# Pairwise-field products: the load of the next tile's x asked for inside a tile instead of at its head

## The chip, the cores and the metric

One core of one Trainium2 chip. The metric is the time of one execution on the device in microseconds (us), median of three runs. All trace times below count from the start of the profiled span.

## The reference, cut to what matters

```
PAIRS = all (i, j) with i < j of 32 fields            # 496 pairs
v_i = x[:, PAIRS[:, 0], :]                            # x: 4096 x 32 x 64, float32
v_j = x[:, PAIRS[:, 1], :]
proj = einsum('bpe,pfe->bpf', v_i, W)                 # W: 496 x 64 x 64
y = proj * v_j                                        # 4096 x 496 x 64
```

Every pair of fields multiplies the first field's 64 numbers by a 64x64 matrix of its own and then, element by element, by the second field's 64 numbers. The output is 520 MB, the input x 33.6 MB, the weights 8.4 MB.

## The kernel before, in words

The batch is cut into 32 tiles of 128 rows; a tile's x is 128 x 2048 (1 MB, 8 KB in each partition). The weights w stay in SBUF. x is held in two buffers (x_rows, L110), and turned copies of x in one (x_turned, L111), since a matmul needs the 64 numbers of a field on partitions.

A tile is worked off in 21 steps of two units each, 42 units in all (L37 to L53); a unit is up to 1024 output columns. For a unit, TensorE (PE) multiplies into one of four PSUM slots (L247 for even fields, L255 for odd ones), VectorE (DVE) multiplies the slot by x_rows into a place of the stage (L293) and counts `unit_done` up by one (L296). Units 0 to 31 are fields 0 to 15, in pairs of steps; units 32 to 41 are the short fields at the end.

The output of a tile goes out in seven stores (L67), here k0 to k6, each asked for by SyncE (SP) when the last unit that it needs is done (L162 to L165). k0 is fields 0 to 3 (unit 8 done), k1 fields 4 to 7 (unit 16 done), k5 fields 20 to 23, k6 fields 24 to 30. In each partition a store writes one contiguous row. The stage has six places: k0 to k5 have one each, and k6 goes into the place of k2 (L68), so that DVE, ahead of the first unit of k6 (unit 38 of 0 to 41), waits until the k2 of the same tile has landed (L291). Below, T is the moment of that landing, once a tile.

x is turned in two halves by eight transposes each (L209 to L214). The second half of a tile is turned ahead of step 6 of that tile; the first half of the next tile is turned ahead of step 18 (L59, L60, L262 to L268), behind a wait on the landing of the next tile's x (L266). ScalarE (ACT) copies each turned half from PSUM to x_turned (L187 to L191), and between these copies asks for the next tile's x (L184, L185, L193 to L201). Its instructions in a tile run in the order in which they are written: before the change, first the wait for the end of the tile before (L197) and the load (L198), then the copy of this tile's second half (L199), then that of the next tile's first half (L201). The buffer that the load fills is free once the tile before is done.

The stores go through the queue of SP, in order, and the loads of x through the queue of ACT; both use the same 16 DMA engines, of which each carries 8 of the 128 partitions of each transfer.

Of the kernel before, what the change touches and what calls it, by code (L numbers as in the profile page):

```python
# [52 lines left out]
UNITS = 2 * N  # L53
# [4 lines left out]

TURN_SECOND_BEFORE = 6  # L59
TURN_NEXT_BEFORE = 18  # L60
assert TURN_SECOND_BEFORE < FIRST_STEP_OF_GROUP[GROUPS // 2] <= TURN_NEXT_BEFORE
SLOTS = 4
RING_A_TILE = UNITS + 2
# [37 lines left out]
def build(nc, x, wt, out):  # L101
    with ExitStack() as ctx:  # L102
# [3 lines left out]
        def sem(name):  # L106
            return ctx.enter_context(nc.semaphore(name))
# [16 lines left out]
        unit_done = sem("unit_done")  # L124
# [4 lines left out]
        def over_tiles(engine, tile):  # L129
            tile(0, 0, True, False)  # L130
            with engine.Fori(0, (TILES - 2) // 2) as n:
                tile(2 * n + 1, 1, False, False)
                tile(2 * n + 2, 0, False, False)
            tile(TILES - 1, 1, False, True)

        def place_of(u):

            return u + (u // 2 >= TURN_SECOND_BEFORE) + (u // 2 >= TURN_NEXT_BEFORE)

        def slot_at(place):  # L140
            return slots[place % SLOTS]

        SECOND_PLACE = 2 * TURN_SECOND_BEFORE
        NEXT_PLACE = 2 * TURN_NEXT_BEFORE + 1
        FIRST_TURN_SLOT = slots[SLOTS - 1]
# [10 lines left out]
        def x_landings(t, buffer):  # L156
            return (t - buffer) * 8 + 16

        @block.sync
        def _(sp):  # L160
            def tile(t, buffer, first, last):
                for k in range(STORES):  # L162
                    sp.wait_ge(unit_done, t * UNITS + LAST_UNIT_OF_STORE[k] + 1)
                    a, n = STORE_START[k], STORE_COLS[k]
                    sp.dma_start(out[bass.ds(t * P, P), a:a + n], stage_of(k)).then_inc(stored[STORE_PLACE[k]], 16)  # L165

            for g in range(GROUPS):
                a, n = GROUP_START[g], GROUP_PAIRS[g] * EMBED
                sp.dma_start(w[:, a:a + n], wt[:, a:a + n]).then_inc(w_landed[g], 16)
            over_tiles(sp, tile)  # L170

            for place in range(PLACES):
                sp.wait_ge(stored[place], 16 * STORES_AT[place] * TILES)
# [8 lines left out]
        @block.scalar  # L182
        def _(act):
            def load_x(t, buffer):  # L184
                act.dma_start(x_rows[:, buffer, :], x[bass.ds(t * P, P), :]).then_inc(x_landed[buffer], 16)  # L185

            def evacuate_turned(count, half, slot):  # L187
                act.wait_ge(half_turned, count)
                a = half * GROUPS // 2
                nc.scalar.activation(x_turned[:, a:a + GROUPS // 2, :],  # L190
                                     slot[:, :].rearrange("p (g b) -> p g b", b=P), COPY).then_inc(x_turned_ready, 1)  # L191

            def tile(t, buffer, first, last):  # L193
                if not last:
                    if not first:

                        act.wait_ge(unit_done, t * UNITS)  # L197
                    load_x(t + 1, 1 - buffer)  # L198
                evacuate_turned(2 * t + 2, 1, slot_at(SECOND_PLACE))  # L199
                if not last:  # L200
                    evacuate_turned(2 * t + 3, 0, slot_at(NEXT_PLACE))  # L201

            load_x(0, 0)
            evacuate_turned(1, 0, FIRST_TURN_SLOT)
            over_tiles(act, tile)

        @block.tensor
        def _(pe):
            def turn(buffer, half, slot):  # L209
                for n in range(GROUPS // 2):  # L210
                    g = half * GROUPS // 2 + n
                    last = nc.tensor.transpose(slot[:, n * P:(n + 1) * P],  # L212
                                               x_rows[:, buffer, g * P:(g + 1) * P], identity[:, :])
                last.then_inc(half_turned, 1)  # L214
# [45 lines left out]
            def tile(t, buffer, first, last):  # L260
                for p in range(N):
                    if p == TURN_SECOND_BEFORE:  # L262
                        wait_for_slot(t, SECOND_PLACE, first, last)
                        turn(buffer, 1, slot_at(SECOND_PLACE))
                    if p == TURN_NEXT_BEFORE and not last:
                        pe.wait_ge(x_landed[1 - buffer], x_landings(t + 1, 1 - buffer))  # L266
# [54 lines left out]
```

## Time and profile before

| | |
|---|---|
| median of three runs | 1346.87 us (1346.84 to 1347.04) |
| the profiled execution's own time | 1346.77 us |
| its span in the trace | 1345.0 us |
| PE busy / DVE busy / ACT busy | 93% / 88% / 5% of the span |
| moved over the span | 562.16 MB, mean 418 GB/s |
| granted clock of TensorE, mean | 0.954 |

The span is 1.8 us shorter than the profiled execution's time; what lies around it is not in the trace. A busy PE is not PE at its peak, as matmuls are pipelined. In a view of stretches the share of the DMA engines counts the whole time of those packets that start in the stretch, so that it can be above 1 in a short one.

### The profile page before, as it was taken

The numbers are of one execution on the slowest core, as the hardware profiler recorded it, in microseconds if no ns is written. First come the engines' busy times: TensorE is split into PE (matmuls) and PEld (weight loads), VectorE is DVE, ScalarE is ACT, GpSimd is POOL, SyncE is SP. The second block draws the span as 40 slices with busy tenths as digits, with TensorE's granted clock in tenths as the row PEclk, the third lists the DMA queues.
The fourth block names the chain that finished last, engine by engine and source line by source line (L and its number), as shares of the span: only waits on it lengthen the run. The fifth ranks groups of instructions, "written<-read, shape, count | busy, mean of one in ns | idle before, by whom it ended". The sixth has DMA issues, their size and how long they took to land.

```text
span 1345.0 us, 15797 instructions
## 1 busy us (share of the span) xinstructions
PE 1254.7 (93%) x5376; PEld 693.9 (52%) x5376; DVE 1186.0 (88%) x1504; ACT 66.8 (5%) x65; POOL 0.7 (0%) x6
## 2 busy tenths in 40 slices
PE   7999999999999999999999999999999999999995
PEld 3455455555555554555555555545555555555553
DVE  5889989899898898889899898988889898989886
ACT  0000000000000000000000000000000000000000
POOL 0000000000000000000000000000000000000000
PEclk9999989899899999999999899999999898999998
DMA  9999999999999999999999999999999999999999
GB/s 396 420 431 428 429 406 418 419 425 419 420 419 416 430 419 416 417 416 414 430 414 411 420 415 433 426 413 416 425 422 419 401 417 430 407 430 425 415 395 397
DMA packets 39176, 562.16 MB, mean 418 GB/s; under 512 B 4480, under 2 KB 4864, under 8 KB 10496
## 3 DMA queue, kind: packets, MB, share of 16 engines
q1 hardware_dynamic: 34560, 528.50, 93.8%
q10 hardware_dynamic: 4608, 33.56, 5.9%
q8 instruction: 5, 0.08, 0.0%
q14 instruction: 3, 0.02, 0.0%
HBM read 41.94 MB, written 520.09 MB: 418 GB/s over the span
## 4 chain that ended last, share of the span: by engine, by line
PE 59%; DMA 32%; DVE 5%; issue 2%; SPq 0%; DVEq 0%; ACT 0%
DMA out<-stage 32%; PE slot L255 30%; PE slot L247 26%; DVE stage L293 5%; PE slot L212 3%; DMA x_rows<-x 1%; SPq L165 0%; ACT x_turned L190 0%; DVEq L291 0%; DVEq L102 0%
## 5 line engine op out<-in xcount | busy, mean ns | idle before, releaser
L293 DVE TENSOR_TENSOR stage<-slot,x_rows 128x512 f32<-128x512 f32 (+15 forms) x1504 | 1186.0, 854 | 148.0 <-PE slot L247 87.2
L247 PE MATMUL slot<-w,x_turned 64*128 64x512 f32 (+4 forms) x2560 | 1071.5, 554 | 67.4 <-DVE stage L293 66.3
L255 PE MATMUL slot<-w,x_turned 64*128 64x512 f32 (+3 forms) x2304 | 984.6, 562 | 0.6
L255 PEld LDWEIGHTS slot<-w,x_turned 64*128 64x128 f32 x2304 | 406.9, 194 | 360.5 <-DVE stage L293 220.7
L247 PEld LDWEIGHTS slot<-w,x_turned 64*128 64x128 f32 x2560 | 438.5, 193 | 254.1 <-DVE stage L293 176.9
L190 ACT ACTIVATE x_turned<-slot 128x1024 f32<-128x1024 f32 x64 | 65.5, 1024 | 1239.5 <-PE slot L212 1239.5
L212 PE MATMUL slot<-identity,x_rows 128*128 128x128 f32 x512 | 70.8, 282 | 8.5 <-DMA x_rows<-x 8.5
L212 PEld LDWEIGHTS slot<-identity,x_rows 128*128 128x128 f32 x512 | 55.5, 142 | 22.6 <-issue 18.7
L190 ACT ACT_TABLE_LOAD x1 | 1.3, 1283 | 1.2 <-PEq L314 1.2
L179 POOL TENSOR_SCALAR_AFFINE_SELECT identity<-identity 128x128 f32<-128x128 f32 x1 | 0.3, 294 | 0.2 <-POOL identity L177 0.2
L177 POOL MEMSET identity<- 128x128 f32 x1 | 0.2, 205 | 0.3 <-POOLq L314 0.3
L314 POOL MEMSET const-bfloat16-1.0<- 128x1 bf16 x1 | 0.1, 102 | 0.0
L314 POOL MEMSET const-uint8-127<- 128x1 uint8 x1 | 0.1, 102 | 0.0
L314 POOL MEMSET const-float32-0.0<- 128x1 f32 x1 | 0.1, 99 | 0.2 <-issue 0.2
L314 POOL MEMSET const-float32-1.0<- 128x1 f32 x1 | 0.1, 99 | 0.0
## 6 DMA issues: line engine op xcount, KB each, us to landing
out<-stage SPq DMA_DIRECT2D x32, 3776.0 KB, 13.6
out<-stage SPq DMA_DIRECT2D x32, 3264.0 KB, 13.6
out<-stage SPq DMA_DIRECT2D x32, 2752.0 KB, 13.8
out<-stage SPq DMA_DIRECT2D x32, 2240.0 KB, 13.7
out<-stage SPq DMA_DIRECT2D x32, 1728.0 KB, 15.5
out<-stage SPq DMA_DIRECT2D x32, 1216.0 KB, 13.2
x_rows<-x ACTq DMA_DIRECT2D x32, 1024.0 KB, 10.5
out<-stage SPq DMA_DIRECT2D x32, 896.0 KB, 14.1
```

The lines of the kernel that those rows point to most:

```text
L177: nc.gpsimd.memset(identity[:, :], 0.0).then_inc(identity_zeroed, 1)
L179: nc.gpsimd.affine_select(out=identity[:, :], in_=identity[:, :], compare_op=NOT_EQUAL, fill=1.0, base=0, pattern=[[-1, P]], channel_multi ...
L190: nc.scalar.activation(x_turned[:, a:a + GROUPS // 2, :], slot[:, :].rearrange("p (g b) -> p g b", b=P), COPY).then_inc(x_turned_ready, 1)
L212: last = nc.tensor.transpose(slot[:, n * P:(n + 1) * P], x_rows[:, buffer, g * P:(g + 1) * P], identity[:, :])
L247: done = nc.tensor.matmul(even_slot[:, col:col + cols], x_turned[0:EMBED, i // 2, :], w[0:EMBED, wcol:wcol + cols], start=True, stop=True)
L255: done = nc.tensor.matmul(odd_slot[:, col:col + cols], x_turned[EMBED:P, i // 2, :], w[EMBED:P, wcol:wcol + cols], start=True, stop=True)
L293: done = nc.vector.tensor_tensor(stage_of(k)[:, a:a + n], slot[:, col:col + n], x_rows[:, buffer, j * EMBED:j * EMBED + n], MULT)
L314: nc = bacc.Bacc("TRN2", target_bir_lowering=False, num_devices=1)
```

## The change

The load of the next tile's x stands behind the copy of the second half, and waits until 14 units of the tile are done. In the first tile, where it stood unguarded at the head, it now waits in the same way. The number of loads, their size and their queue stay as they are.

```
+LOAD_X_AT_UNIT = 14
...
             def tile(t, buffer, first, last):
-                if not last:
-                    if not first:
-
-                        act.wait_ge(unit_done, t * UNITS)
-                    load_x(t + 1, 1 - buffer)
                 evacuate_turned(2 * t + 2, 1, slot_at(SECOND_PLACE))
                 if not last:
+
+                    act.wait_ge(unit_done, t * UNITS + LOAD_X_AT_UNIT)
+                    load_x(t + 1, 1 - buffer)
                     evacuate_turned(2 * t + 3, 0, slot_at(NEXT_PLACE))
```

## Rows read from the trace of the kernel before

**Rows 1.** The page, parts 1 and 3: engines; DMA queues (packets, MB, share).

```profile
PE 1254.7 (93%) x5376; PEld 693.9 (52%) x5376; DVE 1186.0 (88%) x1504; ACT 66.8 (5%) x65; POOL 0.7 (0%) x6
...
q1 hardware_dynamic: 34560, 528.50, 93.8%
q10 hardware_dynamic: 4608, 33.56, 5.9%
```

**Rows 2.** The page, part 6: DMA issues, count, KB each, median us to landing.

```profile
out<-stage SPq DMA_DIRECT2D x32, 3776.0 KB, 13.6
...
out<-stage SPq DMA_DIRECT2D x32, 2240.0 KB, 13.7
out<-stage SPq DMA_DIRECT2D x32, 1728.0 KB, 15.5
out<-stage SPq DMA_DIRECT2D x32, 1216.0 KB, 13.2
x_rows<-x ACTq DMA_DIRECT2D x32, 1024.0 KB, 10.5
out<-stage SPq DMA_DIRECT2D x32, 896.0 KB, 14.1
```

**Rows 3.** The chain in order of time: start us, us, what (tiles 16, 24, 30).

```profile
700.44 12.86 DMA out<-stage
...
1030.01 13.60 DMA out<-stage
...
1277.38 13.93 DMA out<-stage
```

**Rows 4.** Waits: who for whom, us in total, times, longest us.

```profile
PE slot L247 <- DVE stage L293: 66.3, 32, 3.3
DVE stage L293 <- DMA out<-stage: 51.9, 31, 2.9
...
PE slot L212 <- DMA x_rows<-x: 8.5, 1, 8.5
```

**Rows 5.** Stretches, tile 31's head: stretch, length, busy by engine, PEclk, DMA share, GB/s.

```profile
1300.00:1302.00 2.00, 2.00 (x9) 0.95 (x8) 2.00 (x2) 0.00 (x0) 0.00 (x0) 1.00 1.00 419
1303.50:1304.00 0.50, 0.50 (x4) 0.00 (x0) 0.50 (x2) 0.00 (x0) 0.00 (x0) 1.00 0.07 29
1304.50:1305.00 0.50, 0.50 (x3) 0.19 (x1) 0.50 (x1) 0.00 (x0) 0.00 (x0) 1.00 2.04 874
```

**Rows 6.** Timeline of SP: k0 asked for, tiles 0, 17, 25, 31 (start us, us).

```profile
24.00 0.34 SPq L165 DMA_DIRECT2D out<-stage  x1
...
725.00 0.33 SPq L165 DMA_DIRECT2D out<-stage  x1
...
1057.65 0.33 SPq L165 DMA_DIRECT2D out<-stage  x1
...
1304.03 0.34 SPq L165 DMA_DIRECT2D out<-stage  x1
```

**Rows 7.** Stretches: the head of tile 25.

```profile
1047.00:1051.00 4.00, 4.00 (x12) 2.83 (x10) 2.36 (x2) 0.00 (x0) 0.00 (x0) 0.50 1.09 404
```

**Rows 8.** Timeline of ACT, DVE (units 12 and 13) and PE, tile 15.

```profile
633.96 0.37 ACTq L185 DMA_DIRECT2D x_rows<-x  x1
...
646.64 2.36 DVE L293 TENSOR_TENSOR stage<-slot,x_rows 128x1024 f32<-128x1024 f32 x2 [0.58 <-PE slot L247]
...
663.99 1.09 PE L212 MATMUL slot<-identity,x_rows 128*128 128x128 f32 x8
```

**Rows 9.** DMA queues from 633.9 to 637.8: all that moved.

```profile
q1 hardware_dynamic: 143, 1.52, 103.9%
```

**Rows 10.** DMA from 639 to 642: totals, then packets, MB, share by queue.

```profile
DMA packets 154, 1.19 MB, mean 398 GB/s; under 512 B 16, under 2 KB 16, under 8 KB 31
...
q10 hardware_dynamic: 78, 0.64, 50.3%
q1 hardware_dynamic: 76, 0.55, 48.7%
```

## The prediction

> **What bounds it now.** I read the page's engine and queue parts first. PE is busy for 93% of the span and DVE for 88%, but the two DMA queues together fill 93.8% + 5.9% = 99.7% of the 16 DMA engines' time [rows 1]. The price of a byte follows: 528.50 MB over 16 engines in 0.938 x 1345.0 us is 26.2 KB per us and engine. So a row of k0 (3776 KB / 128 = 30208 B) takes 1.15 us, one of k1 (102 pairs of 256 B) 1.00, of k4 (1728 KB / 128) 0.53, of k5 0.37, of k6 0.27; a row of x is 0.059 x 1345.0 x 16 / 4096 rows = 0.31 us, and the eight rows of a load on each engine 2.48 us [rows 1, 2].
>
> The chain comes second. It goes once a tile through the landing of a store, and the reader should add start and length. The landings are at 713.30, 1043.61 and 1291.31: 8 and 6 tiles apart, 41.29 and 41.28 us a tile, although the stores were 12.86 to 13.93 us under way [rows 3]. That is T, the landing of k2. The queues' price gives the same: a tile's stores are (528.50 MB less 8.39 of w) / 512 = 1.016 MB on each engine, 38.80 us, and with the load 41.28 us [rows 1]. A tile lasts as long as the DMA engines need for its bytes, and the waits show who yields: DVE waits for T in 31 tiles, 51.9 us in all, 1.67 a tile [rows 4]. The slack is on DVE and PE.
>
> Third, stretches at the head of the last tile, the one place where no load of x is asked for. All engines are busy until 1302; from 1303.5 the share is 0.07, which is one engine of 16; from 1304.5 k0 arrives and all are busy again [rows 5]. So one engine runs late behind the other fifteen and never stops. T is its landing, and it sets the tile.
>
> **The change, part by part.** *Bytes and instructions.* 31 loads move, none is added. ACT's wait costs nothing: ACT is 5% busy [rows 1], behind the wait stands only the copy of the next first half, which follows the turn at step 18, and SP and POOL are not passed. The load was asked for right at the tile's end, together with k6; it now stands between k0 and k1. The late engine's sum is the same, 38.80 + 2.48 us. Term: 0 us, as long as it always has rows to move. Two things can break that.
>
> *The queue at the head of a tile.* At T the late engine still has k3 to k6 ahead of it: 6080 KB, 389,120 B an engine, 14.86 us [rows 2]. Today the load adds 2.48 us to this; afterwards it doesn't. k0 must have arrived by T + 14.86. It was asked for at T + 11.70 in tile 17 (725.00 - 713.30) and at T + 14.04 in tile 25 (1057.65 - 1043.61) [rows 3, 6]. The difference is PE: it stands still for up to 3.3 us around T, once a tile, since the slots are full while DVE waits [rows 4], and at the head of tile 25 its granted clock is 0.50, 1.2 instead of 2.4 GHz [rows 7]. What k0 is late shortens the next wait for T: with 1.67 us of wait on average and 2.9 at the longest [rows 4], where k0 is earliest, the average k0 is asked for at about T + 11.70 + 1.2 = T + 12.9 (an estimate). From request to first rows it is 0.5 to 1.0 us: asked for at 1304.03, moving in the stretch from 1304.50 to 1305.00 [rows 5, 6]. Average arrival up to T + 13.9: 1.0 us to spare; worst tile T + 15.0: 0.15 us lost. Tile 31 has just this order already: T at 1291.31, so rows until 1306.17, and k0 there at 1305.0 at the latest. Bounds: 0, and 3.8 us from request to first row, as for x in [rows 8, 9], where 3.8 us behind the request not one packet was x's; that would lose 12.9 + 3.8 - 14.86 = 1.8 us a tile. I take 0.5 us in all, as tile 31 is the nearer row. The other fifteen engines will run dry for part of each head; that costs nothing while the late one doesn't.
>
> *Is x there in time?* Fourteen units are done at 649.00 in tile 15, and PE begins the turn at 663.99: 15.0 us, 14.8 behind the request (today it has 30) [rows 8]. Today x lands in 10.5 us [rows 2], of which at least 3.8 go before its first row [rows 8, 9], 2.5 are its own rows, and the rest store rows between them: the two queues take turns, 78 packets to 76 [rows 10]. These are short rows today (k4 to k6); they will be rows of k0 and k1. Seven of them at 1.00 to 1.15 us: 3.8 + 2.5 + 7.0 to 8.1 = 13.3 to 14.4 us, or up to 15.5 if x first waits for a row in progress. Stall: 0 to 0.7 us, and it falls on PE ahead of the wait for T, which has 1.67 us on average. Term: 0; late next would be DVE's wait for T, shorter by as much.
>
> Against this move stands a rule. The rows show a load that today lands some 20 us ahead of its use [rows 2, 8] and PE waiting for x only at the start [rows 4]. The Trainium skill (DMA: Bandwidth & Descriptors, Rules for kernel authors) advises to issue a DMA early and to wait for it late. By that rule the change can only lose cover; by the rows the cover given up is spare, and the sum is the same by both.
>
> *The start.* The second load leaves the stretch in which w arrives. w, the first x and the second are 10.5 MB, 25.0 us at the price above; without the second it is 22.5. k0, asked for at 24.00 [rows 6], comes at up to 25.0. With some 2 us until the first byte (an estimate) the queue ends at 24.5: 0.5 us idle. Bounds: 0 and 2.5 us (the load's whole time). I take 0.3.
>
> *Sum.* 0 + 0.5 + 0 + 0.3 = 0.8 us on the profiled execution's 1346.77: 1347.6; the median of the runs lies 0.1 above that execution. I give 1347.5.
>
> **The rivals.** *The queue runs dry* (slower). Place: the late engine between k6 and k0. It decides when k0 arrives after T + 14.86. For it: only 1.0 us on average is spare, and tiles with the slow clock have none. Against: tile 31. With 2 us from request to first row the average arrival is at the edge, about half of the tiles lose, 0.5 us over all, x 30 = 15 us: 1362. With 3.8 us: 1.8 x 30 = 54 us: 1401.
>
> *x comes late* (slower). Place: PE's wait at step 18. It decides when x lands over 14.8 + 1.67 = 16.5 us behind its request, if x's rows do not get every second turn among large rows. If store rows go first in a bunch, say twelve of k1: 3.8 + 12.0 + 2.5 = 18.3, 1.8 us a tile beyond the slack, x 31 = 56 us: 1403. Against: the even turns of [rows 10]. The Trainium skill (DMA: Bandwidth & Descriptors, Queues, rings and completion order) states that an engine drains a whole packet, typically 9 to 17 descriptors, from one queue before it switches to another. Taken as rows, that is this rival.
>
> *x beside large rows is cheaper* (faster). While x and the short rows take turns, 398 GB/s move instead of 418 [rows 1, 10]: 5% of the 6.7 us in which x moves, 0.33 us a tile, 10 us over 31 tiles. If the late engine loses this today and won't among large rows: 1337. Against: the loss may lie on the fifteen, which have time to lose.
>
> **How the numbers follow.** About 0.2%, 2.7 us or 0.09 us a tile, is what a measurement of this kernel can tell from no change. No change of the tile 0.62; dry queue 0.18; x late 0.06; cheaper x 0.14. The first case's own range is 1344 to 1352, with 0.56 of its chance inside 0.2%, 0.05 above and 0.01 below. That makes faster 0.15, same 0.56, slower 0.29 (0.18 + 0.06 + 0.05). The range 1341 to 1361 holds the first case, the smaller half of the cheaper x and most of the lighter dry queues; it leaves out x late and the ends of the others.
>
> **What would show it.** Right: landings of k2 still 41.28 us apart; in every tile a stretch with a DMA share near 0.07 or a little above ahead of k0, as in tile 31; x landing 13 to 15.5 us behind its request; DVE's waits for a store still near 52 us. Wrong: a share of 0.00 ahead of k0 (dry queue), a row in which PE waits for x in most tiles (x late), or landings under 41.2 us apart (cheaper x).

## The result, and the profile after

The changed kernel takes 1392.29 us (median of five runs, 1388.82 to 1394.21) against 1346.87 us: 1.0333 times as long, with a 95% interval of 1.0321 to 1.0344. The forecast was 1347.5 us in a range of 1341 to 1361. The profiled execution has a span of 1390.4 us, 45.4 us more than before.

The page of the changed kernel first: engines and queues, which answer to [rows 1], then the issues by size, which answer to [rows 2].

```profile
PE 1267.1 (91%) x5376; PEld 711.8 (51%) x5376; DVE 1185.0 (85%) x1504; ACT 66.8 (5%) x65; POOL 0.7 (0%) x6
...
q1 hardware_dynamic: 34560, 528.50, 90.6%
q10 hardware_dynamic: 4608, 33.56, 7.9%
...
out<-stage SPq DMA_DIRECT2D x32, 3776.0 KB, 11.3
...
x_rows<-x ACTq DMA_DIRECT2D x32, 1024.0 KB, 10.4
```

The same packets and bytes move (a packet here is one row of a transfer). The queues' share fell from 99.7% to 98.5% of a longer span, so the engines stood still for 0.015 x 1390.4 = 21 us, some 17 us more than before. And x's packets now hold an engine for 0.079 x 1390.4 x 16 / 4096 = 0.43 us a row instead of 0.31: over the run 109.8 us of the engines' time instead of 79.4, some 30 us more. The stores' packets take 2 us less, so the two together are the 45 us, and the longer rows of x are the larger part. x itself lands as fast as before (10.4 us).

The chain in order of time (start, length, what): add the two for T, as in [rows 3].

```profile
38.67 16.24 DMA out<-stage
...
681.86 14.70 DMA out<-stage
723.93 14.63 DMA out<-stage
...
1321.39 14.63 DMA out<-stage
```

T is at 54.91 in tile 0, 696.56, 738.56 and 1336.02 in tile 30: (1336.02 - 54.91) / 30 = 42.70 us a tile, where it was 41.28. That is 30 x 1.42 = 42.6 of the 45.4 us, spread over the tiles. The waits say who stood for it (who for whom, us in total, times, longest), as in [rows 4].

```profile
PE slot L247 <- DVE stage L293: 99.6, 32, 4.4
...
DVE stage L293 <- DMA out<-stage: 85.2, 31, 4.0
...
PE slot L212 <- DMA x_rows<-x: 8.6, 1, 8.6
```

DVE's wait for T has grown from 51.9 to 85.2 us, and PE waits for x only in the first tile. DVE and PE wait more than before, so it is not they that hold the tile up; the stores do.

Where in the tile? Stretches of one us in tile 16 of the changed kernel, T + 22.4 to T + 25.4, where T is the landing in the tile before, 696.56 (columns as in [rows 5]; the last two are DMA share and GB/s):

```profile
719.00:720.00 1.00, 1.00 (x4) 0.29 (x2) 1.00 (x2) 0.00 (x0) 0.00 (x0) 1.00 0.60 66
720.00:721.00 1.00, 1.00 (x4) 0.30 (x4) 1.00 (x2) 0.00 (x0) 0.00 (x0) 1.00 0.65 229
721.00:722.00 1.00, 1.00 (x8) 0.65 (x5) 0.96 (x3) 0.00 (x0) 0.00 (x0) 1.00 0.83 246
```

A packet is booked where it starts, so the first stretch looks emptier than it was. Taken together, the six us from T + 21 have 292 GB/s:

```profile
717.56:723.56 6.00, 6.00 (x25) 3.02 (x21) 5.79 (x8) 0.00 (x0) 0.00 (x0) 1.00 0.95 292
```

In tile 17 of the kernel before (T = 713.30) the same six us read

```profile
734.30:740.30 6.00, 6.00 (x24) 2.58 (x23) 5.96 (x8) 0.00 (x0) 0.00 (x0) 1.00 1.01 437
```

What is moving there? The timelines of ACT and SP, where x and k1 are asked for, and then the DMA totals and queues (packets, MB, share) from 719.6 to 722.6:

```profile
716.04 0.34 ACTq L187 DMA_DIRECT2D x_rows<-x  x1
...
717.29 0.33 SPq L167 DMA_DIRECT2D out<-stage  x1
```

```profile
DMA packets 102, 0.70 MB, mean 235 GB/s; under 512 B 16, under 2 KB 16, under 8 KB 16
...
q10 hardware_dynamic: 86, 0.70, 87.3%
q1 hardware_dynamic: 16, 0.00, 0.2%
```

Three us in which the stores' queue moves nothing: its 16 packets of no bytes only tell that k0 has landed. Only x moves, at 235 GB/s where the span before had 418. The engines are mostly at work: each of the 86 rows of x holds one for 0.873 x 3 x 16 / 86 = 0.49 us. k1, asked for at 717.29, 1.25 us behind x, has no row until 722.6, 5.3 us later. These three us alone lose 3 x (1 - 235 / 418) = 1.3 us. The kernel before has nothing like it at this place.

A second, smaller one is ahead of k0, in tiles where k0 is late. Tile 17 of the changed kernel, k0 asked for at T + 13.89 (timeline of SP, then stretches of half a us):

```profile
752.45 0.33 SPq L167 DMA_DIRECT2D out<-stage  x1
```

```profile
752.00:752.50 0.50, 0.50 (x6) 0.18 (x4) 0.50 (x2) 0.00 (x0) 0.00 (x0) 1.00 0.59 244
752.50:753.00 0.50, 0.50 (x6) 0.26 (x5) 0.50 (x1) 0.00 (x0) 0.00 (x0) 1.00 0.04 14
753.00:753.50 0.50, 0.50 (x4) 0.23 (x2) 0.50 (x2) 0.00 (x0) 0.00 (x0) 1.00 2.25 967
```

In tile 31 of the kernel before one engine of 16 went on for as long as the gap lasted [rows 5]. Here the gap is shorter, but no engine bridges it: what starts in the half us from 752.5 comes to a share of 0.04, less than one engine of 16 (0.0625), and k0 starts only in the next.

### The profile page after: what moved, and what is told of

It reads as the page before. It is cut to its first block, busy times and chain, and to the rows that moved or that the text cites. A ratio compares the mean times of both kernels' runs of the same rounds, so it can differ in the third digit from the quotient of the medians.

```text
span 1390.4 us, 15797 instructions
## 1 busy us (share of the span) xinstructions
PE 1267.1 (91%) x5376; PEld 711.8 (51%) x5376; DVE 1185.0 (85%) x1504; ACT 66.8 (5%) x65; POOL 0.7 (0%) x6
## 4 chain that ended last, share of the span: by engine, by line
PE 58%; DMA 34%; DVE 5%; issue 2%; SPq 0%; DVEq 0%; ACT 0%
DMA out<-stage 33%; PE slot L247 28%; PE slot L255 28%; DVE stage L293 5%; PE slot L212 2%; DMA x_rows<-x 1%; SPq L167 0%; ACT x_turned L192 0%; DVEq L291 0%; DVEq L104 0%
## 5 line engine op out<-in xcount | busy, mean ns | idle before, releaser
L247 PE MATMUL slot<-w,x_turned 64*128 64x512 f32 (+4 forms) x2560 | 1084.3, 561 | 100.7 <-DVE stage L293 99.6
L255 PE MATMUL slot<-w,x_turned 64*128 64x512 f32 (+3 forms) x2304 | 997.1, 568 | 0.5
L247 PEld LDWEIGHTS slot<-w,x_turned 64*128 64x128 f32 x2560 | 447.2, 196 | 298.1 <-DVE stage L293 208.9
L255 PEld LDWEIGHTS slot<-w,x_turned 64*128 64x128 f32 x2304 | 412.5, 197 | 344.1 <-DVE stage L293 212.9
## 6 DMA issues: line engine op xcount, KB each, us to landing
x_rows<-x ACTq DMA_DIRECT2D x32, 1024.0 KB, 10.4
```

What stands on the lines that cost most here:

```text
L247: done = nc.tensor.matmul(even_slot[:, col:col + cols], x_turned[0:EMBED, i // 2, :], w[0:EMBED, wcol:wcol + cols], start=True, stop=True)
L255: done = nc.tensor.matmul(odd_slot[:, col:col + cols], x_turned[EMBED:P, i // 2, :], w[EMBED:P, wcol:wcol + cols], start=True, stop=True)
```

## The experiments

The theory after this reading is the **empty queue**: at unit 14 the engines have only the end of k0 before them; x comes next, and k1, asked for behind x, cannot fill in. What is empty is the stores' queue; the engines hold rows of x alone, and these are slow. Its rivals: **large rows** (x costs this wherever it starts beside rows of 22 to 30 KB), **near requests** (the later of two requests 1.25 us apart is late, whatever they move), and the **head** (the whole loss is that x no longer fills the gap ahead of k0). Ratios are to the kernel before, run on the same chip.

**x at unit 18**, behind k1's request.

```
-LOAD_X_AT_UNIT = 14
+LOAD_X_AT_UNIT = 18
```

> x is asked for at unit 18, some 1.3 us behind k1's request instead of 1.25 us ahead of it. Empty queue (at unit 14 the engines have only the end of k0 to move, x comes next, and k1, asked for behind x, has its first row 5.4 us after its request): k1's rows are ahead of x, its first row comes about 2 us after its request, the low rates at T+22 to T+27 go, the loss ahead of k0 stays; 1346 to 1362 us. Large rows (x costs this wherever it starts beside rows of 22 to 30 KB): no change, about 1392 us. Near requests (the later of two requests that stand 1.25 us apart is late, whatever moves): k1 in time, x late, 1346 to 1365 us. Head (the loss is that x no longer fills the gap ahead of k0): 1385 us or more.

1355.27 us, ratio 1.0057 (1.0040 to 1.0073). Of the 45 us, 37 are back, though x is no more at the head than at unit 14, and still starts beside large rows: the head alone is out, and large rows are in doubt. The rest is another cost, as the waits show:

```profile
PE slot L212 <- DMA x_rows<-x: 73.9, 28, 8.4
...
DVE stage L293 <- DMA out<-stage: 3.8, 7, 0.6
```

Asked for here, x lands after 14.7 us (median), and PE waits for it in nearly every tile, 73.9 us in all. DVE then hardly waits for T any more: the work of DVE and PE with the late x is what sets the tile.

**A small x.** From the third tile on the load at unit 14 brings only 64 of 2048 columns, so that 31/32 of these loads are left out.

```
-            def load_x(t, buffer):
-                act.dma_start(x_rows[:, buffer, :], x[bass.ds(t * P, P), :]).then_inc(x_landed[buffer], 16)
+            def load_x(t, buffer, w_x=EMBED):
+                act.dma_start(x_rows[:, buffer, 0:w_x], x[bass.ds(t * P, P), 0:w_x]).then_inc(x_landed[buffer], 16)
...
+                    load_x(t + 1, 1 - buffer, FIELDS * EMBED if first else EMBED)
```

> From the third tile on only the first 64 columns of x are loaded (256 B of 8 KB a partition), still at unit 14; the rest of the buffer keeps the numbers of earlier tiles, so 31/32 of these loads are left out. That takes 2.4 us a tile off the DMA engines; below about 38.4 us a tile DVE and PE are the bound. Empty queue: k1's first row is 2 to 3 us after its request, nearly no hole between k0 and k1; 1240 to 1300 us. Near requests: k1's first row still 5.4 us after its request, a hole of about 3.3 us with next to nothing in it; 1360 to 1390 us. Head: a hole ahead of k0 of 0.5 us or more remains in every tile.

1280.56 us, one run. The six us from T + 21 (T = 678.90):

```profile
699.90:705.90 6.00, 6.00 (x24) 2.58 (x23) 5.96 (x8) 0.00 (x0) 0.00 (x0) 1.00 1.00 425
```

No hole, with the same requests at the same units: what matters is how much x stands ahead of k1, not that its request is near. Near requests is out.

**x in the stores' queue**, asked for by SP at unit 14, between k0 and k1, and no longer by ACT.

```
                 for k in range(STORES):
+                    if k == 1 and not last:
+                        sp.wait_ge(unit_done, t * UNITS + LOAD_X_AT_UNIT)
+                        sp.dma_start(x_rows[:, 1 - buffer, :],
+                                     x[bass.ds((t + 1) * P, P), :]).then_inc(x_landed[1 - buffer], 16)
...
-                    act.wait_ge(unit_done, t * UNITS + LOAD_X_AT_UNIT)
-                    load_x(t + 1, 1 - buffer)
```

> x is asked for at unit 14 by SP, in the queue of the stores between k0 and k1. Empty queue: x still comes next behind k0, and k1's request is as late as before; if the cost is that nothing but x is there to move, 1380 to 1395 us. If the cost is that two queues take turns (x's rows held up and holding up k0's last rows), most of it goes: 1350 to 1368 us. Near requests: as the changed kernel, 1385 to 1395 us.

1393.42 us, ratio 1.0343 (1.0326 to 1.0360): the same as the changed kernel. From T + 21 (T = 699.11) the rate is as low:

```profile
720.11:726.11 6.00, 6.00 (x25) 3.04 (x21) 5.79 (x8) 0.00 (x0) 0.00 (x0) 1.00 0.97 276
```

That two queues take turns is not the cost, and one queue is no cure.

**x at unit 8 and at unit 12.** At unit 8 the load stands ahead of the copy of the second half, with k0 just asked for; its edit is against the kernel before.

```
+LOAD_X_AT_UNIT = 8
...
                 if not last:
-                    if not first:
-
-                        act.wait_ge(unit_done, t * UNITS)
+                    act.wait_ge(unit_done, t * UNITS + LOAD_X_AT_UNIT)
                     load_x(t + 1, 1 - buffer)
                 evacuate_turned(2 * t + 2, 1, slot_at(SECOND_PLACE))
```

Unit 12 is an edit of the changed kernel.

```
-LOAD_X_AT_UNIT = 14
+LOAD_X_AT_UNIT = 12
```

> x is asked for at unit 8, together with k0, ahead of the copy of the second half: it starts beside k0's 30 KB rows with five or more of them still to come. Empty queue: x takes turns with k0 and is through before k0 is, k1 comes without a hole; the loss at T+22 to T+27 is under 0.3 us a tile; 1345 to 1356 us. Large rows: the same loss as at unit 14, some 1.5 us a tile, only earlier; 1380 to 1395 us. Head alone: as x does not fill the gap ahead of k0 here either, 1385 us or more.

1348.87 us, ratio 1.0018 (1.0009 to 1.0028). x now starts among k0's 30 KB rows, and the DMA totals and queues from 689 to 692 show what that looks like without a hole:

```profile
DMA packets 68, 1.33 MB, mean 443 GB/s; under 512 B 0, under 2 KB 0, under 8 KB 0
...
q1 hardware_dynamic: 35, 1.06, 81.7%
q10 hardware_dynamic: 33, 0.27, 21.3%
```

35 rows of k0 to 33 of x, in turns, at full rate. Large rows is out. x does not fill the gap ahead of k0 here either, since it is asked for together with k0. The page's queues tell what that does over the run:

```profile
q1 hardware_dynamic: 34560, 528.50, 92.5%
q10 hardware_dynamic: 4608, 33.56, 5.9%
```

The engines stand still for 0.016 x 1346.9 = 22 us, as long as in the changed kernel, and yet only 2.3 us are lost. So engines that stand still are not what sets the two apart. The packets are: x's rows are back at 0.31 us, which is 30 of the 43 us between the two runs, and the stores' packets take 0.925 x 1346.9 = 1246 us, where they took 1260 in the changed kernel and 1262 before. Nor is the gap free: it is those 16 us less than before that pay for most of it.

> x is asked for at unit 12, about 2.4 us earlier than at 14 and 3.6 us ahead of k1. Empty queue: the loss shrinks with each row of k0 that x still finds, so something between unit 8 and unit 14: 1358 to 1382 us, k1's first row 3 to 4.5 us behind its request. Large rows: 1385 to 1395 us.

1379.27 us, ratio 1.0247 (1.0223 to 1.0272). The six us from T + 21 (T = 649.31) lie between unit 8 (full rate) and unit 14 (292):

```profile
670.31:676.31 6.00, 6.00 (x25) 3.25 (x24) 5.79 (x8) 0.00 (x0) 0.00 (x0) 1.00 1.00 327
```

The page's line of x's queue lies between them as well:

```profile
q10 hardware_dynamic: 4608, 33.56, 7.0%
```

That is 0.38 us a row of x, against 0.31 at unit 8 and 0.43 at unit 14. The loss grows as fewer rows of k0 are left when x comes: 2 us at unit 8, 33 at 12, 45 at 14.

**x at unit 4**, the earliest place tried: the edit of unit 8 with another number.

```
+LOAD_X_AT_UNIT = 4
```

> x is asked for at unit 4, ahead of the copy of the second half, some 5 us behind the tile's head. Its rows should come at about T+12, with the end of k6 and ahead of k0. Empty queue: k0 is asked for some 4 us behind x, so that there is no long stretch with x alone; 1338 to 1350 us. Large rows: x moves beside short rows, about 1347 us. Near requests: 1347 us or less. Head: the gap ahead of k0 is filled, 1347 us or less.

1349.97 us, ratio 1.0022 (1.0012 to 1.0031). x meets the short rows of k6 and little behind them, and two us from T + 10 (T = 673.57) run below the full rate:

```profile
683.57:685.57 2.00, 1.99 (x8) 0.73 (x7) 2.00 (x3) 0.00 (x0) 0.00 (x0) 1.00 1.00 297
```

A small dip, and a small price. The gain that was thought possible here did not come.

**x at unit 14, k1 cut in two.** The load stays where the change put it, and the queue is given rows: fields 4 and 5 are stored at unit 12, ahead of x.

```
-STORE_FIELDS = [range(0, 4), range(4, 8), ...
-STORE_PLACE = [0, 1, 2, 3, 4, 5, 2]
+STORE_FIELDS = [range(0, 4), range(4, 6), range(6, 8), ...
+STORE_PLACE = [0, 1, 2, 3, 4, 5, 6, 3]
```

> x stays at unit 14; k1 is cut in two stores, fields 4 and 5 (asked for at unit 12, ahead of x) and fields 6 and 7 (unit 16), each with its own place in the stage, which grows by nothing. Empty queue: rows of the first part stand ahead of x and take turns with it, no stretch with x alone; the loss at T+22 to T+27 goes, 1345 to 1362 us. If the cost is x's start among large rows at this point of the tile, whatever else is queued: 1380 to 1395 us.

1353.25 us, ratio 1.0051 (1.0034 to 1.0068): 39 of 45 us are back with x asked for at the very same unit. From 699 to 701.5, T + 23.4 to T + 25.9, both queues move:

```profile
q1 hardware_dynamic: 49, 0.65, 79.5%
q10 hardware_dynamic: 28, 0.23, 21.6%
```

The six us from T + 21 (T = 675.63) do not look like a cure:

```profile
696.63:702.63 6.00, 6.00 (x24) 3.20 (x24) 5.79 (x8) 0.00 (x0) 0.00 (x0) 1.00 0.91 342
```

That is little more than the 327 of unit 12, in a run that loses a fifth as much. A stretch this short depends on where its packets start; the page's queues count the whole run, and there x is back at 0.31 us a row:

```profile
q1 hardware_dynamic: 39168, 528.50, 93.5%
q10 hardware_dynamic: 4608, 33.56, 5.9%
```

This is the run that shows the empty queue: the place of x is unchanged, only what stands ahead of it is not. As a control, the same cut in the kernel before.

> The kernel before with k1 cut in two stores, as in the run with x at unit 14 and k1 cut; x stays at the tile's head. It tells what the cut costs by itself. Empty queue: between k0 and k1 there was no hole, so the cut gains nothing; one store more a tile; 1345 to 1350 us. If it is 1351 us or more, the cut and not the place of x makes up what was left over with x at unit 14; if it is 1340 us or less, the cut by itself was the gain there.

1348.51 us, ratio 1.0011 (1.0002 to 1.0021). The cut by itself gains nothing; of the 6.7 us that are left with x at unit 14 it accounts for about 1.6. Most of the rest is engines that stand still: 0.6% of 1351.0 us with x at unit 14 and k1 cut, against 0.3% of 1345.0 before.

**x in two halves**, fields 0 to 15 at unit 18, the rest at unit 28; PE waits for the second half ahead of the second turn, DVE at the head of the tile.

```
-LOAD_X_AT_UNIT = 14
+LOAD_X_AT_UNIT = (18, 28)
...
+                    for half in range(2):
+                        act.wait_ge(unit_done, t * UNITS + LOAD_X_AT_UNIT[half])
+                        load_x(t + 1, 1 - buffer, half)
```

> x is loaded in two halves, the first (fields 0 to 15, which the turn at step 18 needs) at unit 18, the second at unit 28, each behind a store's request. Empty queue: no stretch with x alone, and the first half lands in time (9 to 12 us behind a request that stands 13.4 us ahead of the turn), so that PE's wait for x, 2.6 us a tile with the whole load at unit 18, goes; the loss ahead of k0 stays; 1336 to 1352 us. If unit 18's 1355 us are a cost of x among large rows and not of its lateness: 1352 to 1375 us.

1350.87 us, ratio 1.0032 (1.0020 to 1.0045). PE's wait for x is halved, not gone:

```profile
PE slot L218 <- DMA x_rows<-x: 37.6, 31, 7.9
```

A load takes 13.0 us here, longer than the 9 to 12 expected. No version that loads all of x is faster than the kernel before.

## Why the prediction was wrong, point by point

**What bounds the tile** held: the DMA engines, and T. The late engine that never stops, though, was a fact of the kernel before and no law: in the changed kernel no engine goes on through the gap ahead of k0 in tile 17.

**The step that failed** is the term of the bytes and instructions: "The late engine's sum is the same, 38.80 + 2.48 us. Term: 0 us, as long as it always has rows to move. Two things can break that." The term measured 1.42 us a tile. Of it, x's 2.48 us became 8 x 0.43 = 3.44, 0.96 more, and some 0.5 are engines that stand still. The price of 0.31 us was read where rows of stores move beside x, and used for a place where there are none; with such rows (unit 8, k1 cut) it holds again.

A third thing could break the term, and it was not looked for: the queue between k0 and k1. Only the gap between k6 and k0 was checked, as tile 31 shows that one by itself. By the prediction's own sum k0 reaches the engines at T + 13.9 and takes 8 x 1.15 = 9.2 us, so it ends at T + 23.1; in the changed kernel k1 is asked for at T + 20.7, and x 1.25 us ahead of it. That leaves 2.4 us between k1's request and the end of k0. Before, the late engine had x's 2.48 us as well and no gap: T + 14.86 + 2.48 + 9.2 = T + 26.5, some 6 us behind k1's request. This working shows how small the reserve had become, not the hole: with the 0.5 to 1.0 us from request to first row that the prediction took, k1 would still have been in time. That k1 has no row for 5.3 us, and that x alone is slow, no row of the kernel before shows.

**The arrival of x** was in time, as forecast, but for a reason other than the one given. The sum let x take turns with seven rows of k0 and k1 (13.3 to 15.5 us); it landed after 10.4 us, as in the hole there were no rows to take turns with. The error that made x look slow here is the one that made the stores look safe.

**The dry queue** was a rival at 0.18, with the mechanism half right and the wrong place. Its prices, 15 to 54 us, hold the 45 that were measured, but that is luck: they were worked out for the gap ahead of k0 and for engines that stand still, and two thirds of the loss are longer rows of x behind k0. At its own place it came as drawn in a tile with a late k0 (tile 17). What that costs by itself no run shows: at unit 8 it is mixed with the 16 us by which the stores' packets are shorter.

**x late** did not come at unit 14. It came at unit 18 and with the halves. The bunching of store rows ahead of x that would have caused it shows in neither stretch that was read for it: 78 to 76 packets before [rows 10], 35 to 33 with x at unit 8. The rule that the Trainium skill gives for whole packets (DMA: Bandwidth & Descriptors, Queues, rings and completion order), taken as rows, does not describe these two.

**The advice against the move**, to issue early and wait late (the Trainium skill, DMA: Bandwidth & Descriptors, Rules for kernel authors), would have given the right sign. Its reason is not the one at work here: PE waits for x as little as before, 8.6 us in the first tile. What the early request bought was rows behind which the next store had time to arrive.

**Cheaper x beside large rows** has more to it than its chance of 0.14. At unit 8 x moves among 30 KB rows at 443 GB/s in three us, and the stores' packets take 16 us less over the run; in the packet records of the two traces it is k5's rows of 9728 B, beside which x used to move, that fall from 0.45 to 0.37 us. The run is no faster, as the engines stand still for some 17 us more. The prediction priced the gap and the gain one by one; here the two come together and nearly cancel.

**The start** was taken at 0.3 us and measured none: k0 was asked for at 24.01 as before, and the engines were still at work until it came, with a DMA share of 1.04 in the half us from 24.50, the last one ahead of its rows. T of tile 0 came at 54.91, where it was 38.66 + 14.28 = 52.94; that tile has the first hole in it.

## What to carry to other kernels

Where the DMA engines set the time, don't only count bytes; lay out, request by request, when the queue would run out and when the next request arrives, at every boundary in the tile and not only at the one where something is removed. A load can be worth most as filler: move it only to a place where the next store has been asked for already, and which still leaves it time to land before its use. When a transfer has moved, read the queues' packets over a stretch of a few us around it; a queue that shows only its completion packets is a hole, even where the DMA share reads 0.8. Work out the time that one row of each queue takes, before and after: it showed here what the share of busy time hid.

## What the runs showed of the hardware that was not expected

A load with no store rows beside it is slow: 86 of its rows took three us on 16 engines, 235 GB/s, while the same rows among k0's moved at a total of 443. Such engines look busy: x's packets were booked at 0.43 us a row over the run, and 0.49 in those three us, instead of 0.31. And k1, asked for 1.25 us behind a load of 1 MB, has no row on the engines for 5.3 us in tile 16, while on idle engines a store's rows move within 1.05 us of the request (752.45 to 753.50). What inside the engines holds the store back, and why x alone is slow, was not tried and stays open: the runs show only that 64 columns of x ahead of k1 leave no hole, and that the rate is as low with x in the stores' own queue.
